# Setup of a DIN attention kernel: unit-matrix products on TensorE, small loads issued by GpSimd, additive tables copied by ScalarE, first addition moved forward

### What is the reference?

```python
tgt  = concat([target, pos]) @ proj_w + proj_b                # (512, 200, 64)
din  = concat([tgt, seq, tgt - seq, tgt * seq])               # 256 features
h    = sigmoid(din @ w1 + b1)                                 # 80 units
h    = sigmoid(h @ w2 + b2)                                   # 40 units
score = where(mask == 0, -1e9, h @ w3 + b3)                   # (512, 200)
return softmax(score) @ seq                                   # (512, 64)
```

### What does the change do?

Five edits, all in the setup:

1. PE runs products of the unit matrix with itself into an unused part of pA (`warm`): 3 before the target's transposition, 2 behind it, 4 behind the positions' projection, 6 ahead of the main loop.
2. The small loads proj_b, b1, w2, b2, w3 and b3 (12 transfers) go from SP's and ACT's queues to POOL's, between the making of the unit matrix and of `repeat`.
3. ACT, not DVE, copies UA and UB, as soon as `setup_targets` is done.
4. DVE makes b1_2, VA and VB behind the first `targets_first`, not ahead of the second half group; with that, `targets_first(0)` stands right behind `products(1)`, and `transpose_quad(2)` comes behind these steps.
5. `setup_layer2` on PE goes behind `layer1_last(0)`; `layer2_weights` on DVE goes from step 0 to step 1, behind `targets_last(0)`.

```diff
--- before.py
+++ after.py
@@ -187,7 +187,7 @@
 
         SOFT, PART = 4, 5
 
-        TGT_T, W_SET, P_SET, U_SET, B1_SET, V_SET, W2_SET, W3_SET, BIAS_SET = range(1, 10)
+        TGT_T, W_SET, P_SET, B1_SET, V_SET, W2_SET, W3_SET, BIAS_SET = range(1, 9)
         TGT_TR, T_MM, P_MM, U_MM, V_MM, B1_MM, W2_MM, SUM_MM = range(1, 9)
 
         N_W1, N_SMALL, N_W2, N_LATE = 2, 2, 3, 5
@@ -217,17 +217,7 @@
             sp.dma_start(w1_sb[0:D, :, :], w1.rearrange("(n d) h -> d n h", d=D)).then_inc(s_w1, 16)
             for j in range(2):
                 load_squares(sp, 0, j)
-            for h in range(2):
-                sp.dma_start(proj_b2[h * D:(h + 1) * D, :], proj_b.rearrange("(d a) -> d a", a=1))\
-                  .then_inc(s_pb, 16)
-            for j in range(4):
-                load_squares(sp, 1, j)
-            sp.wait_ge(s_zero, 1)
-            for h in range(2):
-                sp.dma_start(b2_2[h * HALF:h * HALF + H2, :], b2.rearrange("(h a) -> h a", a=1)).then_inc(s_late, 16)
-                sp.dma_start(w3_2[h * HALF:h * HALF + H2, :], w3).then_inc(s_late, 16)
-            sp.dma_start(b3_sb[:, :], b3.rearrange("(a b) -> a b", a=1).to_broadcast([P, 1])).then_inc(s_late, 16)
-            for g in range(2, NGRP):
+            for g in range(1, NGRP):
                 if g >= SQRING:
                     sp.wait_ge(s_x1, 2 * (g - SQRING) + 2)
                 for j in range(4):
@@ -261,17 +251,16 @@
             nc.scalar.activation(first_act[:, :], ones[:, :], ACT.Tanh)
             for j in range(2, 4):
                 load_squares(act, 0, j)
-            b1_row = b1.rearrange("(a h) -> a h", a=1)
-            act.dma_start(b1_a[:, :, :], b1_row[:, 0:HALF].unsqueeze(1).to_broadcast([1, 2, HALF])).then_inc(s_small, 16)
-            act.dma_start(b1_b[:, :, :], b1_row[:, HALF:H1].unsqueeze(1).to_broadcast([1, 8, HB])).then_inc(s_small, 16)
             act.wait_ge(s_pset, T_MM)
             nc.scalar.activation(T2[:, :], pT[:, :], ACT.Copy).then_inc(s_aset, 1)
-            act.dma_start(w2_raw[:, :], w2).then_inc(s_w2, 16)
-            for h in range(2):
-                act.dma_start(w2_two[h * HALF:(h + 1) * HALF, :], w2[0:HALF, :]).then_inc(s_w2, 16)
+            act.wait_ge(s_pset, U_MM)
+            nc.scalar.activation(UA[:, :], pL2[0][:, :], ACT.Copy).then_inc(s_aset, 1)
+            nc.scalar.activation(UB[:, :], pB[:, :], ACT.Copy).then_inc(s_aset, 1)
 
             def first_units(u):
                 act.wait_ge(s_za, u + 1)
+                if u == 0:
+                    act.wait_ge(s_vset, V_SET)
                 for i in range(2):
                     h = HidA[u % NZA][:, i, :]
                     last = nc.scalar.activation(h, h, ACT.Tanh, scale=0.5, bias=VA[:, 4 * u + i:4 * u + i + 1])
@@ -320,11 +309,18 @@
 
         @block.tensor
         def _(pe):
+            def warm(count):
+
+                for _ in range(count):
+                    nc.tensor.matmul(pA[:, 512:512 + P], ident[:, :], ident[:, :], start=True, stop=True)
+
+            pe.wait_ge(s_set, 2)
+            warm(3)
             pe.wait_ge(s_tgt, 16)
-            pe.wait_ge(s_set, 2)
             for q in range(Q):
                 last = nc.tensor.transpose(pA[0:D, q * P:(q + 1) * P], tgt_sb[:, q, :], ident[:, :])
             last.then_inc(s_pset, 1)
+            warm(2)
             pe.wait_ge(s_vset, TGT_T)
             pe.wait_ge(s_proj, 16)
             nc.tensor.matmul(pT[:, :], proj_t2[:, :, :].rearrange("k a m -> k (a m)"), tgt_t[:, :],
@@ -332,6 +328,7 @@
             pe.wait_ge(s_pos, 16 * 2)
             nc.tensor.matmul(pL2[3][:, 0:S], proj_p2[:, :, :].rearrange("k a m -> k (a m)"), pos_t[:, :],
                              start=True, stop=True).then_inc(s_pset, 1)
+            warm(4)
 
             def setup_layer1_bias():
                 pe.wait_ge(s_small, 16 * N_SMALL)
@@ -448,11 +445,12 @@
             setup_targets()
             setup_biases()
             setup_layer1_bias()
+            warm(6)
             for n in range(END):
                 if n < NGRP:
                     layer1_first(2 * n)
                 if n == 0:
-                    pe.wait_ge(s_vset, U_SET)
+                    pe.wait_ge(s_aset, 3)
                 c = block_of_last_group(n - ST_LAG)
                 if c is not None:
                     transpose_scores(c, min(n, NGRP))
@@ -464,8 +462,6 @@
                     layer2_first(g)
                 if n < NGRP:
                     layer1_first(2 * n + 1)
-                if n == 0:
-                    setup_layer2()
                 if 0 <= g < NGRP:
                     layer2_last(g)
                 if n < NGRP:
@@ -476,6 +472,8 @@
                     if c is not None:
                         pe.wait_ge(s_soft, SOFT * (c + 1))
                     layer1_last(n)
+                if n == 0:
+                    setup_layer2()
 
         @block.gpsimd
         def _(pool):
@@ -484,6 +482,19 @@
             pool.wait_ge(s_set, 1)
             nc.gpsimd.affine_select(out=ident[:, :], in_=ident[:, :], compare_op=ALU.not_equal, fill=1.0, base=0,
                                     pattern=[[-1, P]], channel_multiplier=1).then_inc(s_set, 1)
+            for h in range(2):
+                pool.dma_start(proj_b2[h * D:(h + 1) * D, :], proj_b.rearrange("(d a) -> d a", a=1)).then_inc(s_pb, 16)
+            b1_row = b1.rearrange("(a h) -> a h", a=1)
+            pool.dma_start(b1_a[:, :, :], b1_row[:, 0:HALF].unsqueeze(1).to_broadcast([1, 2, HALF])).then_inc(s_small, 16)
+            pool.dma_start(b1_b[:, :, :], b1_row[:, HALF:H1].unsqueeze(1).to_broadcast([1, 8, HB])).then_inc(s_small, 16)
+            pool.dma_start(w2_raw[:, :], w2).then_inc(s_w2, 16)
+            for h in range(2):
+                pool.dma_start(w2_two[h * HALF:(h + 1) * HALF, :], w2[0:HALF, :]).then_inc(s_w2, 16)
+            pool.wait_ge(s_zero, 1)
+            for h in range(2):
+                pool.dma_start(b2_2[h * HALF:h * HALF + H2, :], b2.rearrange("(h a) -> h a", a=1)).then_inc(s_late, 16)
+                pool.dma_start(w3_2[h * HALF:h * HALF + H2, :], w3).then_inc(s_late, 16)
+            pool.dma_start(b3_sb[:, :], b3.rearrange("(a b) -> a b", a=1).to_broadcast([P, 1])).then_inc(s_late, 16)
             pool.wait_ge(s_set, 2)
             nc.gpsimd.tensor_copy(repeat[HALF:H1, :, :], ident[HALF:H1, HALF:H1].unsqueeze(1).to_broadcast([HB, 8, HB]))\
               .then_inc(s_set, 1)
@@ -581,17 +592,6 @@
             dve.wait_ge(s_vset, P_SET)
             dve.wait_ge(s_aset, 1)
             products(0)
-            dve.wait_ge(s_pset, U_MM)
-            nc.vector.tensor_copy(UA[:, :], pL2[0][:, :])
-            nc.vector.tensor_copy(UB[:, :], pB[:, :]).then_inc(s_vset, 1)
-            dve.wait_ge(s_pset, B1_MM)
-            nc.vector.tensor_copy(b1_2[:, :], pL2[2][:, 64:66]).then_inc(s_vset, 1)
-            dve.wait_ge(s_vset, B1_SET)
-            for h in range(2):
-                half = slice(h * HALF, (h + 1) * HALF)
-                nc.vector.tensor_scalar(VA[half, 0:S - 2 * h], pL2[1][half, 2 * h:S], b1_2[half, 0:1], 0.5,
-                                        ALU.add, ALU.mult)
-            nc.vector.tensor_scalar(VB[:, :], pL2[2][:, 0:NGRP], b1_2[:, 1:2], 0.5, ALU.add, ALU.mult).then_inc(s_vset, 1)
             transpose_quad(1)
             products(1)
 
@@ -682,13 +682,24 @@
                     dve.wait_ge(s_l2, g - NZB + 1)
                 nc.vector.tensor_tensor(HidB[g % NZB][:, :], pB[:, :], UB[:, :], ALU.add).then_inc(s_zb, 1)
 
-            dve.wait_ge(s_vset, V_SET)
+            dve.wait_ge(s_aset, 3)
+            targets_first(0)
+            dve.wait_ge(s_pset, B1_MM)
+            nc.vector.tensor_copy(b1_2[:, :], pL2[2][:, 64:66]).then_inc(s_vset, 1)
+            dve.wait_ge(s_vset, B1_SET)
+            for h in range(2):
+                half = slice(h * HALF, (h + 1) * HALF)
+                nc.vector.tensor_scalar(VA[half, 0:S - 2 * h], pL2[1][half, 2 * h:S], b1_2[half, 0:1], 0.5,
+                                        ALU.add, ALU.mult)
+            nc.vector.tensor_scalar(VB[:, :], pL2[2][:, 0:NGRP], b1_2[:, 1:2], 0.5, ALU.add, ALU.mult).then_inc(s_vset, 1)
             for n in range(END):
                 if 0 <= n - 1 < NGRP:
                     targets_last(n - 1)
+                if n == 1:
+                    layer2_weights()
                 if n + 1 < NGRP:
                     transpose_quad(2 * n + 2)
-                if n < NGRP:
+                if 0 < n < NGRP:
                     targets_first(2 * n)
                 c = block_of_last_group(n - ST_LAG)
                 if c is not None:
@@ -700,8 +711,6 @@
                     transpose_quad(2 * n + 3)
                 if n < NGRP:
                     targets_first(2 * n + 1)
-                if n == 0:
-                    layer2_weights()
                 if n + 1 < NGRP:
                     products(2 * n + 3)
                 if n == NGRP:
```

### What does the profiler show before the change?

How to read it: one execution, slowest core, us unless ns; L and a number is a source line. 1 busy time by engine, 2 the same in 40 slices (tenths; PEclk the granted TensorE clock), 3 DMA queues, 4 the chain that set the end, 5 groups by cost and what they waited for, 6 DMA issues and landing times.

```text
span 286.3 us, 5499 instructions
## 1 busy us (share of the span) xinstructions
PE 253.4 (89%) x2084; PEld 75.2 (26%) x2084; DVE 237.9 (83%) x331; ACT 151.9 (53%) x257; POOL 193.7 (68%) x125
## 2 busy tenths in 40 slices
PE   4658999999999999999999999999999999987200
PEld 1313332232322322323223223222232232222000
DVE  3499999797897997988979979879799799549596
ACT  2003378556664675566647655756486558556200
POOL 2000000059989799799898997998979979976650
PEclk9997999999999999999999999999999999999955
DMA  7989999999999999999999999899999962503100
GB/s 120 171 123 184 172 166 252 226 150 335 161 230 263 174 319 151 155 328 154 238 254 184 326 169 203 258 177 237 238 173 331 176 243 60 235 0 96 51 0 18
DMA packets 216749, 53.68 MB, mean 187 GB/s; under 512 B 209556, under 2 KB 210068, under 8 KB 216724
## 3 DMA queue, kind: packets, MB, share of 16 engines
q1 hardware_dynamic: 211640, 52.70, 83.5%
q10 hardware_dynamic: 5084, 0.64, 1.5%
HBM read 53.20 MB, written 0.13 MB: 186 GB/s over the span
## 4 chain that ended last, share of the span: by engine, by line
PE 84%; DVE 9%; SPq 2%; DMA 1%; ACT 1%; issue 1%; DVEq 0%; ACTq 0%
PE pA L389 31%; PE pL L415 16%; PE pB L399 16%; PE pL L422 9%; PE pB L435 8%; DVE mix_v L637 3%; PE pB L445 3%; DVE pA L644 2%; DVE X L541 1%; DMA proj_b<-in_L_rec_proj_b 1%; SPq L210 1%; SPq L221 1%; DVE X L550 1%; ACT G L286 1%; DVE HidA L676 0%
## 5 line engine op out<-in xcount | busy, mean ns | idle before, releaser
L519 POOL TENSOR_TENSOR mix<-mix 128x260 f32<-128x260 f32 (+5 forms) x51 | 96.9, 1900 | 5.2 <-POOL acc L512 0.5
L286 ACT ACTIVATE G<-pL,bias 128x512 f32<-128x512 f32 x100 | 60.6, 688 | 70.4 <-PE pL L422 70.4
L277 ACT ACTIVATE HidA<-HidA,VA 128x512 f32<-128x512 f32 x100 | 67.0, 725 | 34.0 <-DVE HidA L676 34.0
L676 DVE TENSOR_TENSOR HidA<-pA,UA 128x1024 f32<-128x1024 f32 x50 | 60.7, 1213 | 24.1 <-PE pA L389 23.3
L508 POOL TENSOR_TENSOR mix<-seq_sb,E 128x4096 f32<-128x4096 f32 (+3 forms) x13 | 77.2, 5940 | 4.9 <-ACT E L314 4.6
L550 DVE SCALAR_TENSOR_TENSOR X<-pT,P_pair,X 128x512 f32<-128x512 f32 x100 | 69.9, 739 | 0.2
L541 DVE STREAM_TRANSPOSE X<-squares 128x1024 f32<-128x1024 f32 x50 | 61.7, 1234 | 0.0
L389 PE MATMUL pA<-X,w_seq 64*64 64x512 f32 x400 | 55.1, 621 | 4.2 <-DVE HidA L676 3.7
L389 PE MATMUL pA<-X,w_sb 64*64 64x512 f32 x400 | 53.5, 606 | 0.0
L506 POOL MEMSET masked<- 128x64 f32 x11 | 1.7, 151 | 71.2 <-ACT E L314 71.2
L415 PE MATMUL pL<-HidA,w2A 64*64 64x512 f32 x400 | 48.6, 601 | 0.0
(11 more groups left out here) (90 smaller groups left out, 108.2 us busy)
## 6 DMA issues: line engine op xcount, KB each, us to landing
squares<-in_L_rec_sequence_emb SPq DMA_DIRECT2D x98, 256.0 KB, 4.7
seq_sb<-in_L_rec_sequence_emb SPq DMA_DIRECT2D x12, 2048.0 KB, 9.3
seq_sb<-in_L_rec_sequence_emb SPq DMA_DIRECT2D x1, 1024.0 KB, 5.2
squares<-in_L_rec_sequence_emb ACTq DMA_DIRECT2D x2, 256.0 KB, 6.3
mask_i<-in_r_mask SPq DMA_DIRECT2D x1, 400.0 KB, 5.2
tgt_sb<-in_L_rec_target_emb SPq DMA_DIRECT2D x1, 128.0 KB, 2.2
out_dram<-result SPq DMA_DIRECT2D x1, 128.0 KB, 2.0
w_sb<-in_L_rec_w ACTq DMA_DIRECT2D x1, 80.0 KB, 3.1
```

The costliest lines, as they stand in the source:

```text
L277: last = nc.scalar.activation(h, h, ACT.Tanh, scale=0.5, bias=VA[:, 4 * u + i:4 * u + i + 1])
L286: nc.scalar.activation(G[p % NG][:, :], pL2[p % 4][:, :], ACT.Tanh, scale=0.5, bias=bias2[:, 0:1])\
L519: nc.gpsimd.tensor_tensor(mix[:, 0:k, 0:n, :], mix[:, 0:k, 0:n, :], mix[:, 0:k, n:2 * n, :], ALU.add)\
L676: nc.vector.tensor_tensor(HidA[u % NZA][:, :, :], pA[:, :].rearrange("p (i b) -> p i b", i=2), UA[:, :].unsqueeze(1).to_broadcast([P, 2, 5 ...
```

### How long did it take before?

| | |
|---|---|
| median of 3 runs | 289.61 us (289.15 to 290.76) |
| the profiled execution | 288.42 us |
| its span, first to last instruction | 286.3 us |
| PE busy | 253.4 us (89%) |
| DVE busy | 237.9 us (83%) |
| POOL busy | 193.7 us (68%) |
| ACT busy | 151.9 us (53%) |

### Did it help?

The kernel now needs 1.0% less time.

The changed kernel takes **286.38 us** (median of 20 runs, 284.94 to 289.24) against 290.16 us (20 runs, 287.79 to 290.84) for the one before on the same chip: ratio **0.9899 [0.9874, 0.9924]**. Its profiled execution took 286.22 us, 2.2 less than the 288.42 of before, with a span of 284.3 us.

A forecast was written before the change was run, and what follows sets the result against it. DVE's queue from first transposition to third `targets_first` was taken to set the start of PE's gapless stretch. 1.4 + 1.2 + 0.6 = 3.2 us off 288.42 gives 285.2; half the 1.2 us spread makes 285.8 us (284.0 to 288.4).

The forecast's parts named there:

- What bounds the start: Setup: DVE's queue from its first transposition to the third `targets_first`, 20.00 us, decides when PE's gapless stretch starts.
- The signs that it named: Trace after: transposition at 10.2 to 10.9, P_pair near 9, `targets_first(0)` ending near 17.2, stretch near 29.1, no `layer2_inputs` wait.
- One sign of being wrong: Setup: the prediction would be wrong if PE were what `targets_first(0)` waits for.
- Start of DVE's queue, 1.4 us: Setup on DVE: first transposition moves from 12.12 to 10.7, released by first-group squares instead of proj_b; worth 1.4 us.
- POOL's issues, p = 0.6 us: POOL's queue in setup: each of twelve loads takes 0.6 us to issue, the last landing at 11.8, before DVE needs it.
- The rival of a slow POOL: DVE's wait in `layer2_inputs`: begins at 1.25 us per issue; at 2.0 a 9.0 us stall gives 294.2 us; chance 0.13.
- UA and UB, 1.2 us, and the 0.58 us wait: DVE's setup: moving both copies to ACT saves 1.2 us; DVE's wait for `layer1_first(1)` goes, saving 0.6 us.
- The clock was up by 13.5: PE ahead of `layer1_first(0)`: nearly pauseless work from 4.84 to about 11 brings full clock by 13.5, ending that call at 15.5.
- the falling clock: PE's waits before 17.2 and 23.9: the clock falls again, about 1.6 us extra, 286.8 or 287.4 us; chance 0.11.
- Every us by which it starts sooner should come out at the end.: PE's gapless stretch and tail: their work is unchanged, so all the start's gain should reach the end.
- The unit products: PE's setup: 15 products raise the clock; rival has them on the path at half clock, middle 288.8 us, chance 0.09.
- the rival's working: PE at half clock: six unit products end near 17.2, `layer1_first(0)` near 20.9, 4.9 us late, 290.1 us; chance 0.09.

The follow-up runs named there:

- e12: Changed kernel without any unit products, and with b1_2, VA and VB on DVE ahead of the first `targets_first` again: 289.76 us, ratio 0.9981.
- e4: Changed kernel with more unit products: 14 instead of 6 ahead of the loop, 8 behind `layer1_first(0)`, 5 behind `setup_layer2`: 288.31 us, ratio 0.9913.
- e3: Kernel before with only the twelve small loads moved to POOL's queue: 289.51 us, ratio 0.9965.
- e1: Changed kernel without its 15 unit products; loads, copies and order as changed: 288.39 us, ratio 0.9965.
- e8: Changed kernel unaltered, timed again on another chip: 288.43 us, ratio 0.9953.
- e5: Changed kernel copying only half of each block of the sequence from the third block on: 287.27 us, ratio 0.9907.
- e2: Changed kernel with the twelve small loads back on SP's and ACT's queues: 289.92 us, ratio 0.9991.
- e9: Changed kernel with ACT issuing its two group 0 squares where half of w1 stood, and POOL issuing that half: 288.79 us, ratio 0.9966.
- e10: Changed kernel unaltered, timed once more as a reference on another chip: 288.99 us, ratio 0.9967.
- e6: Kernel before copying only half of each block of the sequence from the third block on: 290.52 us, ratio 1.0005.
- e7: Kernel before unaltered, profiled once more on another chip: one run, 290.6 us.
- e11: Changed kernel without the six unit products ahead of the loop, the other nine kept: 288.09 us, ratio 0.9942.

### Why was the prediction right, and where it was off?

The forecast was 285.8 us (284.0 to 288.4) with 285.2 for the profiled execution; measured were 286.38 and 286.22. Direction and mechanism are those of the profile.

- **What bounds the start.** DVE's queue from the first transposition to the third `targets_first`: right but for one stop on PE, and the chain of after shows it link by link.
- **The signs that it named.** P_pair near 9, squares as the releaser, no wait in `layer2_inputs` and a gapless loop came as said. The first transposition (11.07, not 10.2 to 10.9), the end of `targets_first(0)` (18.12, not 17.2) and the start of the stretch (29.85, not 29.1) came late. One sign of being wrong came too: `targets_first(0)` waited for PE.
- **Start of DVE's queue, 1.4 us.** Measured 12.12 - 11.07 = 1.05. The named next holder, the squares, was right; they landed at 11.04, and not within 10.2 to 10.7. ACT's queue asked for its two in time, but the last to land was issued at 4.08 and took 6.96 us: longer than the 6.6 of the earlier trace rows.
- **POOL's issues, p = 0.6 us.** Measured 0.52 to 0.73, 0.54 on average. The last load, expected at 11.8, was issued at 7.64 and with 4.0 us to landing was there at 11.6; DVE reached `layer2_inputs` at 20.4 without waiting. The rival of a slow POOL, from 1.25 us on, is out. The figure of about 1 us in the Trainium skill, "DMA: Bandwidth & Descriptors", section "Latency and other measured facts", is for the first byte and not for an issue; as an estimate of p it was too high, and the measurement decides. What the loads on POOL's queue might do to the stream of squares was not asked (see below).
- **UA and UB, 1.2 us, and the 0.58 us wait.** Both as predicted. From the start of the first transposition DVE was ready for `targets_first(0)` 5.39 us later (16.46); the working had 5.3 (16.0 - 10.7). From the end of `targets_first(0)` to that of the third it took 29.72 - 18.12 = 11.60, against 11.72, with no wait in it.
- **A term that was missing: 0.44 us.** The clock was up by 13.5, as I took it, but it fell again at 14.8. Only the first half of `layer1_first(0)` ran near full clock. The prediction had the falling clock as a rival, yet put it behind `targets_first(0)`; it hit the call ahead of it, after 2.4 us of waiting. In all 2.41 us of start were gained, not 3.2: 0.37 from later squares, 0.44 from this wait.
- **"Every us by which it starts sooner should come out at the end."** This step holds for the profile at hand (222.75 us of loop in both; only 0.4 us went in the tail) but not as a rule. It failed in e12 (4.1 us lost), e4 (3.0), e3 (2.7), e1 (1.3) and e8 (0.7). The prediction asked what is late next in the setup, but not in the stretch behind it: next behind PE there is the stream on SP's queue. The chain and the waits of e12 and e1 show it, and in e5, with less of it, the waits of e8 are gone.
- **The unit products.** I took them to keep the clock up, with a chance of 0.09 that they come to stand on the path. They did in e2, e9 and e10 (and, 14 of them at full clock, in e4), and the rival's working was good: it had `layer1_first(0)` end near 20.9, e10 shows 16.77 + 3.48 = 20.25. Its chance looks too small: e10 is one of three profiles of the changed kernel. Its "against" rested on pauses in PE's work before; e10 had next to none and the clock still rose only at 19.9.

So the number was right with a start that gained 0.8 us less than worked out, and luck has a part in how near 286.38 is to 285.8. The two profiles are 2.2 us apart, the medians of that series 3.8: the rest is spread, of which the forecast had kept 0.6 us by a guess. In two later series, against the kernel before on the same chip, the same kernel reached 0.9953 [0.9917, 0.9989] and 0.9967 [0.9934, 1.0000], smaller gains than on the first, with medians (288.43, 288.99) above the forecast's range. The causes seen are the late clock (e10) and the stream (e8); how often each occurs was not measured. Seven of the first series' 20 runs lie at 288.1 to 288.7 us with a mean granted clock of 0.958 or 0.959. No profile of the changed kernel is of that group (0.952, 0.952, 0.974), so its cause is open.

**Left open.** Why the stream keeps up in some executions and not in others. An early start is not all of it: e3 starts only 0.4 us sooner than the kernel before and lost 2.7 in the loop, and e9 and e10 start late, lose nothing, and yet DVE waits for squares in their loops (4.5 us in four waits, 1.3 in one). All kernels with such waits have the twelve loads on POOL's queue; before, e2, e6 and e7, with the loads on SP's and ACT's, have none.

SP's queue narrows it down. It issues one block of the sequence per two groups, and its rows give an estimate of what the stream needs for both: from the first block to the tenth, less what SP waited for free buffers in that stretch. e2, then e8, which differ in the queue of the loads:

```profile
46.65 1.36 SPq L241 DMA_DIRECT2D seq_sb<-in_L_rec_sequence_emb  x1
...
223.08 1.67 SPq L241 DMA_DIRECT2D seq_sb<-in_L_rec_sequence_emb  x1
...
SPq L210 <- DVE X L555: 7.0, 5, 1.9
SPq L241 <- POOL mix L522: 1.0, 2, 0.7
```

```profile
43.71 1.59 SPq L231 DMA_DIRECT2D seq_sb<-in_L_rec_sequence_emb  x1
...
222.25 1.58 SPq L231 DMA_DIRECT2D seq_sb<-in_L_rec_sequence_emb  x1
...
SPq L210 <- DVE X L552: 2.5, 4, 1.1
SPq L231 <- POOL mix L519: 0.7, 1, 0.7
```

That is (176.4 - 8.0) / 9 = 18.7 us in e2 and (178.5 - 3.2) / 9 = 19.5 in e8, while PE takes 19.23 for two groups (138.54 - 119.31, two starts of `layer2_last` in the kernel before). By the same working the kernel before has 18.7 and e7 18.4, and with the loads on POOL's queue the changed kernel's other two profiles have 19.0 and 19.2, e11 19.5, e1 19.6, e12 19.7, e3 and e4 19.8 and e9 19.9. The profiles above 19.23 are those in which DVE waits repeatedly. So the move of the loads, which brings the start forward, goes with a slower stream in both pairs that differ in it alone (e2 and the changed kernel, the kernel before and e3). Each is one execution; why it should be so, and why it differs between executions of one kernel, stays open. It is also not shown that the changed kernel, e4 or e11 is the best of them: their intervals overlap.

### What carries over to other kernels?

Before a start is shortened, measure what the next resource has to spare in the stretch behind it: here the transfers were no bound for the kernel before and became one in several executions of those that start sooner. Matmuls that are there to raise the clock stand in the same queue as the real ones, and where the clock doesn't rise they cost nearly double (2.9 us for six, not 1.6) at the worst place; put them only where PE waits for something that is certain to come later. And a single profile of a short setup shows one of several starts: repeat it before its half microseconds are read.

### What did the runs show of the hardware?

- The same instructions got the upper clock at very different times: with PE busy from 1.56 us on in the same order, the changed kernel ran at full clock from about 4.6 us in its first profile, and from 19.9 us in e10. e4 had it at about 11.
- A full-clock stretch ended inside a call, at 14.8 us, 0.9 us after PE had begun to work again from a wait of 2.4 us, and the half clock then lasted to 21.6.
- Twelve issues on POOL's queue took 6.5 us (1.73 to 8.22), 0.54 us each, less than the 0.60 of ACT's for w2, and its small transfers landed 2.7 to 4.3 us after issue.
- Two groups of squares and a block of the sequence took an estimated 18.4 to 18.7 us of SP's queue in three profiles with the small loads on SP's and ACT's queues (before, e2, e7), and 19.0 to 19.9 in nine with them on POOL's, though these loads had all landed by 12.3 us.
